# Scales spread over partitions by TensorE, x in four loads, fewer rounding operations

**Trace summary.** One profiled execution on the slowest core, in us unless ns is written; L12 is line 12 of the kernel. 1 busy time (PEld: TensorE's weight loads), 2 busy tenths in 40 slices (PEclk: granted clock), 3 DMA queues, 4 the chain that ended last, 5 costly groups with the idle time before them and its releaser, 6 DMA issues.

```text
span 1670.7 us, 33688 instructions
## 1 busy us (share of the span) xinstructions
PE 1628.3 (97%) x9948; PEld 1381.6 (83%) x9948; DVE 1250.4 (75%) x2256; ACT 1012.5 (61%) x1987; POOL 810.0 (48%) x512
## 2 busy tenths in 40 slices
PE   5699999999999999999999999999999999999999
PEld 4488888888888888888888888888888888888887
DVE  4878884888758885688847887488865888578873
ACT  4467763677437773577626775377734776367751
POOL 3736760466405762166603765056730767136650
PEclk9799999999999999999999999999999999999999
DMA  6154422243303432143212443033420443123411
GB/s 187 41 150 109 119 58 47 78 123 99 83 13 102 118 93 59 32 123 100 81 47 68 122 110 83 0 108 100 115 60 22 122 110 83 47 62 104 128 43 50
DMA packets 96894, 142.04 MB, mean 85 GB/s; under 512 B 36209, under 2 KB 36337, under 8 KB 96753
## 3 DMA queue, kind: packets, MB, share of 16 engines
q1 hardware_dynamic: 96160, 141.26, 31.4%
q10 hardware_dynamic: 720, 0.62, 0.1%
HBM read 136.50 MB, written 5.34 MB: 85 GB/s over the span
## 4 chain that ended last, share of the span: by engine, by line
PE 93%; DVE 4%; DMA 1%; ACT 1%; issue 1%; SPq 0%; DVEq 0%; ACTq 0%
PE ps L848 45%; PE ps L1032 21%; PE ps L999 7%; PE ps L988 6%; PE ps L975 6%; PE ps L963 4%; DVE y_lo L807 1%; PE ps L867 1%; PE ps L1016 1%; DVE b_T L621 1%; PE ps L899 0%; DMA acc<-x_dram 0%; PE ps L858 0%; DMA pair_vectors<-ys 0%; ACT b_T L414 0%
## 5 line engine op out<-in xcount | busy, mean ns | idle before, releaser
L310 POOL TENSOR_TENSOR w_lo<-w_raw,w_hi 128x512 fp32r<-128x512 f32 x150 | 195.4, 1306 | 687.9 <-ACT w_hi L410 669.2
L848 PE MATMUL ps<-xn_hi,w_hi 128*128 128x512 f32 x1184 | 481.4, 407 | 0.0
L848 PE MATMUL ps<-xn_hi,w_lo 128*128 128x512 f32 x1184 | 463.3, 391 | 0.0
L848 PE MATMUL ps<-xn_lo,w_hi 128*128 128x512 f32 x1184 | 462.0, 390 | 0.0
L520 ACT ACTIVATE ps<-rows,vec 128x128 f32<-128x128 f32 x1024 | 308.9, 353 | 76.4 <-DVE ys L795 45.2
L848 PEld LDWEIGHTS ps<-xn_hi,w_lo 128*128 128x128 f32 x1184 | 222.6, 188 | 49.2
L848 PEld LDWEIGHTS ps<-xn_hi,w_hi 128*128 128x128 f32 x1184 | 223.5, 189 | 40.9 <-issue 1.4
L848 PEld LDWEIGHTS ps<-xn_lo,w_hi 128*128 128x128 f32 x1184 | 223.7, 189 | 40.0
L807 DVE TENSOR_TENSOR y_lo<-ys,y_hi 128x512 fp32r<-128x512 f32 x128 | 105.5, 829 | 166.9 <-ACT y_hi L560 166.9
L560 ACT ACTIVATE y_hi<-ys 128x512 fp32r<-128x512 f32 x128 | 78.9, 629 | 220.3 <-PE ps L1032 219.6
L1032 PE MATMUL ps<-wo_hi,y_hi 128*128 128x512 f32 x512 | 203.2, 397 | 5.3 <-DVE y_lo L807 5.3
(11 more groups left out here) (136 smaller groups left out, 2424.0 us busy)
## 6 DMA issues: line engine op xcount, KB each, us to landing
w_raw<-w_in_dram SPq DMA_DIRECT2D x148, 256.0 KB, 3.3
yoff<-exp_cumsum SPq DMA_DIRECT2D x128, 224.0 KB, 3.6
rows<-cumsum_rows SPq DMA_DIRECT2D x64, 256.0 KB, 3.7
wo_raw<-w_out_dram SPq DMA_DIRECT2D x64, 256.0 KB, 2.7
rows<-cumsum_rows SPq DMA_DIRECT2D x64, 192.0 KB, 3.9
rows<-cumsum_rows SPq DMA_DIRECT2D x64, 128.0 KB, 3.9
rows<-cumsum_rows SPq DMA_DIRECT2D x64, 64.0 KB, 4.1
pair_vectors<-ys SPq DMA_DIRECT2D x1, 2112.0 KB, 6.5
```

Of the source, the lines that this page charges most:

```text
L310: eng.tensor_tensor(w_lo[slot][:, :], w_raw[slot][:, :], w_hi[slot][:, :].bitcast(F32), ALU.subtract).then_inc(lo_ready[slot], 1)
L848: ins = eng.matmul(dst[:, h, :], w[slot][:, kt * P:(kt + 1) * P], a[:, kt, h * HALF:(h + 1) * HALF], start=(kt == 0 and n == 0), stop=(kt ...
```

**Old kernel.**

| what | before |
|---|---|
| time, median of 3 runs | 1671.98 us (1671.05 to 1673.25) |
| the profiled execution: its own time, its span | 1672.45 us, 1670.7 us |
| busy share PE / DVE / ACT / POOL | 97% / 75% / 61% / 48% |
| TensorE waits for normalised x at line 876 | 18.1 us, once |
| TensorE waits for dt at line 908 | 15.3 us, once |
| last tile of x has landed, by the chain of waits | 12.46 us |
| line 606, reciprocal of 128x8 | 0.20 us |
| projections of dt and of the first x block, by the chain of waits | 24.24 to 35.24 us |

**Reference program.**

```python
x = hidden_states                       # (1, 1024, 512)
xn = layernorm(x)
out = x + attn(xn) + ffn(xn)

def ffn(x, weight, bias, weight_scale, weight_zp):      # weight 512x512, groups of 32 inputs
    w_g = weight.reshape(out_ch, in_ch // 32, 32)
    q = clip(round(w_g / weight_scale + weight_zp), 0, 15)
    dq = ((q - weight_zp) * weight_scale).reshape(out_ch, in_ch)
    return x @ dq.T + bias

def attn(x):                            # a Mamba-2 mixer: 128 heads of 64, 8 groups, state 128
    gate, xBC, dt = split(x @ in_proj_w.T)
    xBC = silu(conv4(xBC) + conv_b)
    dt = softplus(dt + dt_bias)
    y = chunked_state_space_scan(xBC, dt, -exp(A_log)) + D * x
    y = groupwise_rmsnorm(y * silu(gate)) * norm_w
    return y @ out_proj_w.T
```

**Change tried.** The 16 rows of scales, zero points and inverse scales are spread over the partitions by TensorE: a 0/1 matrix `pick` of 16x512, built on GpSimd, is multiplied with the 16x512 rows, 12 full-precision matmuls in all, and ScalarE copies each result from PSUM. The reciprocal now works on 16 partitions of 512 columns and not on 128 of 64. x comes in four loads of 512 KB instead of eight, and the first two blocks of w_in follow behind x on the queue of SyncE. Rounding takes two operations on ScalarE for each tile, and one on VectorE that clips at 15 and subtracts the zero point; GpSimd then only multiplies by the scale. The order of these operations on all engines is changed, and two waits of SyncE move into the loop. A memset of `sqs` moves from VectorE to GpSimd.

```diff
@@ -104,6 +103,8 @@
         ffn_z = bg[:, :, :].rearrange("p t (k o) -> p (t k) o", o=HID)
         ffn_s = xc[:, :, :].rearrange("p t (k o) -> p (t k) o", o=HID)
         ffn_inv = rows[:, :, :, :, :].rearrange("p b h c i -> p b (h c i)")
+        zp_raw, scale_raw = yoff[0:QG, 0:HID], yoff[0:QG, HID:]
+        pick, inv_raw = sqs[0:QG, 0:HID], sqs[0:QG, HID:]
 
 
         ps = ctx.enter_context(nc.psum_tensor("ps", [P, 8, HALF], F32))
@@ -115,19 +116,22 @@
         def ffn_ps(i):
             return ps[:, 4 + i % 4, :]
 
+        def scale_ps(n):
+            return ps[:, n, :] if n < 2 * KT else ps[:, 2 + n % 2, :]
+
         fa, ft, fn, fy = flat(ps_a), flat(ps_t), flat(ps_n), flat(ps_y)
 
 
         ecs_d = nc.dram_tensor("exp_cumsum", [HEADS, SEQ], F32, kind="Internal").ap()
         acs_d = nc.dram_tensor("cumsum_rows", [SUB, HEADS, NCH, SP_ROWS], F32, kind="Internal").ap()
-        inv_d = nc.dram_tensor("inverse_scales", [HID // QUANT_GROUP, HID], F32, kind="Internal").ap()
         vec_d = nc.dram_tensor("pair_vectors", [P, PAIRS * VEC], F32, kind="Internal").ap()
 
 
-        x_in = [sem(f"x_in{i}") for i in range(8)]
+        x_in = [sem(f"x_in{i}") for i in range(4)]
         dt_in, par_in, bias_in = sem("dt_in"), sem("par_in"), sem("bias_in")
-        raw_scale_in, inv_ready, inv_out = sem("raw_scale_in"), sem("inv_ready"), sem("inv_out")
-        inv_in, zp_in, scale_in, ffn_in = sem("inv_in"), sem("zp_in"), sem("scale_in"), [sem(f"ffn_in{kt}") for kt in range(KT)]
+        raw_scale_in, raw_zp_in, inv_ready = sem("raw_scale_in"), sem("raw_zp_in"), sem("inv_ready")
+        pick_ready, scale_spread, scale_kept = sem("pick_ready"), sem("scale_spread"), sem("scale_kept")
+        ffn_in = [sem(f"ffn_in{kt}") for kt in range(KT)]
         raw_in = [sem(f"raw_in{s}") for s in range(2)]
         cpar_in = [sem(f"cpar_in{s}") for s in range(2)]
         vec_in = [sem(f"vec_in{s}") for s in range(2)]
@@ -177,10 +181,11 @@
 
         @block.sync
         def _(sp):
-            sp.dma_start(inv_raw[:, :], q_scale.rearrange("g (a o) -> (g a) o", o=INV_W)).then_inc(raw_scale_in, 16)
+            sp.dma_start(scale_raw, q_scale).then_inc(raw_scale_in, 16)
+            sp.dma_start(zp_raw, q_zp).then_inc(raw_zp_in, 16)
             x_tiles = x.rearrange("(i p) k -> p i k", p=P)
-            for i in range(8):
-                sp.dma_start(acc[:, i, :], x_tiles[:, i, :]).then_inc(x_in[i], 16)
+            for i in range(4):
+                sp.dma_start(acc[:, 2 * i:2 * i + 2, :], x_tiles[:, 2 * i:2 * i + 2, :]).then_inc(x_in[i], 16)
 
             def load_w(slot, row, after=None):
 
@@ -198,23 +203,12 @@
             def load_ffn(kt):
                 sp.dma_start(ffn_w[kt], w_ffn[kt * P:(kt + 1) * P, :]).then_inc(ffn_in[kt], 16)
 
-            def load_scales(dst, src, landed):
-
-                by_block = src.rearrange("(k j) o -> j k o", k=KT)
-                for j in range(P // QUANT_GROUP):
-                    rows_j = slice(j * QUANT_GROUP, (j + 1) * QUANT_GROUP)
-                    sp.dma_start(dst[rows_j, :, :], by_block[j].unsqueeze(0).to_broadcast([QUANT_GROUP, KT, HID])).then_inc(landed, 16)
-
-            load_ffn(0)
-            sp.wait_ge(inv_out, 16)
-            load_scales(ffn_inv, inv_d, inv_in)
-            load_scales(ffn_z, q_zp, zp_in)
+            load_w(0, DT0)
+            load_w(1, X0)
+            for kt in range(KT):
+                load_ffn(kt)
             load_w(0, B0, 1)
             load_w(1, C0, 1)
-            load_ffn(1)
-            load_scales(ffn_s, q_scale, scale_in)
-            load_ffn(2)
-            load_ffn(3)
             load_cpar(0, 0)
             load_cpar(1, PAIRS)
             sp.dma_start(cpar_c[:, :], conv_par[bass.ds((PAIRS + GROUPS) * P, P), :]).then_inc(cpar_in[0], 16)
@@ -243,8 +237,6 @@
             sp.wait_ge(dt_act, 7)
             sp.dma_start(vec_d, tt).then_inc(scratch_out, 16)
 
-            sp.wait_ge(scratch_out, 16 * (SUB + 2))
-            sp.wait_ge(mask_step, 7)
             with sp.Fori(0, GROUPS) as g:
                 with sp.Fori(0, PPG // 2) as pp:
                     for par in range(2):
@@ -254,9 +246,12 @@
                         load_w(0, q + Z0, slot_no(g, p))
                         load_cpar((1 + par) % 2, (q + 1), conv_no(g, p) - 1)
 
+                        sp.wait_ge(scratch_out, 16 * (SUB + 2))
+
                         sp.wait_ge(res_added, START + q)
                         sp.dma_start(vec[par][:, :], vec_d[:, bass.ds(q * VEC, VEC)]).then_inc(vec_in[par], 16)
 
+                        sp.wait_ge(mask_step, 7)
                         sp.wait_ge(e_ready, START + q * 2)
                         load_rows(q)
 
@@ -293,6 +288,13 @@
             eng.memset(quant_bias[:, 0:1], -ROUND).then_inc(mask_step, 1)
             eng.memset(quant_bias[:, 1:2], QUANT_MAX).then_inc(mask_step, 1)
             eng.memset(after[:, :], 1.0).then_inc(mask_step, 1)
+            eng.memset(pick, 1.0).then_inc(pick_ready, 1)
+            pool.wait_ge(pick_ready, 1)
+            eng.affine_select(out=pick, in_=pick, compare_op=ALU.is_ge, fill=0.0, base=0,
+                              pattern=[[1, HID]], channel_multiplier=-QUANT_GROUP).then_inc(pick_ready, 1)
+            pool.wait_ge(pick_ready, 2)
+            eng.affine_select(out=pick, in_=pick, compare_op=ALU.is_ge, fill=0.0, base=QUANT_GROUP - 1,
+                              pattern=[[-1, HID]], channel_multiplier=QUANT_GROUP).then_inc(pick_ready, 1)
             pool.wait_ge(mask_step, 6)
             eng.affine_select(out=ident[:, :], in_=ident[:, :], compare_op=ALU.not_equal, fill=1.0, base=0,
                               pattern=[[-1, P]], channel_multiplier=1).then_inc(const_ready, 1)
@@ -310,51 +312,45 @@
                 eng.tensor_tensor(w_lo[slot][:, :], w_raw[slot][:, :], w_hi[slot][:, :].bitcast(F32),
                                   ALU.subtract).then_inc(lo_ready[slot], 1)
 
-            split_lo(0, 0, True)
-            split_lo(1, 0, True)
-
-
             def quantise(kt):
                 w = ffn_w[kt]
                 pool.wait_ge(ffn_in[kt], 16)
-                pool.wait_ge(inv_in, KT * 16)
+                pool.wait_ge(scale_kept, KT + kt + 1)
                 eng.tensor_tensor(w, w, ffn_inv[:, kt, :], ALU.mult).then_inc(ffn_quant, 1)
                 pool.wait_ge(ffn_quant, kt * 2 + 1)
-                pool.wait_ge(zp_in, KT * 16)
                 eng.tensor_tensor(w, w, ffn_z[:, kt, :], ALU.add).then_inc(ffn_quant, 1)
 
-            def dequantise(kt):
+            def rescale(kt):
                 w = ffn_w[kt]
-                if kt < 2:
-                    pool.wait_ge(ffn_round, kt * 4 + 4)
-                else:
-                    pool.wait_ge(ffn_clip, (kt - 2) * 2 + 2)
-                eng.tensor_tensor(w, w, ffn_z[:, kt, :], ALU.subtract).then_inc(ffn_deq, 1)
-                pool.wait_ge(ffn_deq, kt * 2 + 1)
-                pool.wait_ge(scale_in, KT * 16)
+                pool.wait_ge(ffn_clip, kt + 1)
+                pool.wait_ge(scale_kept, 2 * KT + kt + 1)
                 eng.tensor_tensor(w, w, ffn_s[:, kt, :], ALU.mult).then_inc(ffn_deq, 1)
 
             def ffn_low(kt):
                 w = ffn_w[kt]
                 ks = slice(kt * HID, (kt + 1) * HID)
                 pool.wait_ge(ffn_hi, kt + 1)
-                pool.wait_ge(ffn_deq, kt * 2 + 2)
                 eng.tensor_tensor(wo_lo[:, ks], w, wo_hi[:, ks].bitcast(F32), ALU.subtract).then_inc(ffn_lo, 1)
 
             quantise(0)
+            split_lo(0, 0, True)
+            split_lo(1, 0, True)
             quantise(1)
+            quantise(2)
+            quantise(3)
             split_lo(0, 1)
             split_lo(1, 1)
-            quantise(2)
-            quantise(3)
-            pool.wait_ge(ffn_quant, 8)
+            rescale(0)
+            rescale(1)
+            ffn_low(0)
+            ffn_low(1)
+            rescale(2)
+            rescale(3)
+            ffn_low(2)
+            ffn_low(3)
             eng.memset(rows[:, :, :, :, :], FAR).then_inc(mask_step, 1)
-            dequantise(0)
-            dequantise(1)
-            dequantise(2)
-            dequantise(3)
-            for kt in range(KT):
-                ffn_low(kt)
+            pool.wait_ge(vec_turned, 1)
+            eng.memset(sqs[:, :], 0.0).then_inc(sqs_clear, 1)
 
             pool.wait_ge(ln_step, 30)
             pool.wait_ge(bias_in, 16)
@@ -419,49 +415,53 @@
                 act.wait_ge(taps, (no + 1) * 6 - early)
                 eng.activation(dst[:, :], dst[:, :], ACT.Silu).then_inc(conv_done, 1)
 
-            for slot, row in ((0, DT0), (1, X0)):
-                nc.scalar.dma_start(w_raw[slot][:, :], w_in[row * P:(row + 1) * P, :]).then_inc(raw_in[slot], 16)
             nc.scalar.dma_start(dtb[:, :], dt_bias).then_inc(dt_in, 16)
             nc.scalar.dma_start(a_row[:, :], a_log.rearrange("h o -> o h").to_broadcast([P, HEADS])).then_inc(dt_in, 16)
-            act.wait_ge(inv_ready, 1)
```

(99 more changed lines are left out.)

**Estimate beforehand.** TensorE was taken to bound the kernel (97% busy), so only the opening could pay: projections end 37.7 us instead of 35.2, yet the first FFN tile starts 6.3 us earlier and keeps that, giving 1665.5 us, range 1661 to 1670.5.

**After the run.** The edit hardly moved the run time (+0.43%).

| what | before | changed |
|---|---|---|
| time, median | 1672.17 us (6 runs, 1671.05 to 1673.25) | 1678.83 us (6 runs, 1677.12 to 1681.62) |
| ratio to before, 95% interval | | 1.0043 (1.0031 to 1.0054) |
| the profiled execution: its own time, its span | 1672.45 us, 1670.7 us | 1681.62 us, 1679.9 us |

The kernel became slower by 6.7 us, where 6.5 us less had been forecast; 1678.83 lies outside the range of 1661 to 1670.5. The profiled execution of the changed kernel was the slowest of its six, 2.8 us above their median, so distances read from its trace come out somewhat larger than those of the medians: the two profiled executions lie 9.2 us apart, the medians 6.7 us.

A forecast was written before the change was run, and what follows sets the result against it.

The forecast's parts named there:

- account of dt: Opening, on ScalarE and VectorE: fewer rounding operations and clips ahead of dt, so dt ends at about 52.5 us instead of 58.6.
- the stretch ahead of dt: Opening up to the end of the first projections: they were to end at about 37.7 us instead of 35.2.
- I count 1 us gained: Before the transposes: earlier x, mostly eaten by a scale reciprocal of some 3.3 us, still gains 1 us.
- partly quicker, since GpSimd is less busy: The three VectorE operations that end dt, about 2.18 us each before, were estimated to end at about 52.5 us.
- the four late spreading matmuls: On TensorE after the transposes: four of the 12 spreading matmuls delay the second projection by 3.4 us.
- eight spreading matmuls: On TensorE before the transposes: eight of 12, priced at 1.72 us for two, fall where it idled 18.1 us.
- 6.3 + 2.5 = 8.8 us: First FFN tile 6.3 us earlier, at about 60.5 us, although the projections end at about 37.7 us instead of 35.2.
- strongest way to be slower: In the pair loop: two more SyncE waits at an assumed 0.1 us lose 12.8 us over 64 pairs, about 1678 us; doubted.
- The loads hoisted over a wait: Between first FFN tile and loop: gain nothing, as ScalarE waited for the last FFN sum, not rows, until 97.62 us.
- The reciprocal of the scales: On VectorE ahead of the statistics: with 512 columns per partition it takes some 3.3 us.
- a fall between spreading and transposes: On TensorE in the opening: its clock falls again there, costing 1 to 2 us; a smaller way to be slower.

**Why the prediction was wrong.**

The forecast was 6.5 us faster, the kernel became 6.7 us slower. Its account of dt was right, its account of the stretch ahead of dt was not.

**The main cause: GpSimd's work now falls on VectorE's normalisation of x and stretches it from 3.74 to 10.34 us.** Before the change GpSimd had split the first two blocks of w_in by 9.4 us and then waited for repeated loads of the scales until 19.77 us; the eight normalising operations ran from 16.06 to 19.80 at 0.47 us each. In the changed kernel those blocks of w_in are split late, since ScalarE rounds them only behind its copies of the scales and the square root, and the scales are there early; GpSimd splits and quantises without a pause from 19.0 to 29.9 us, and the same eight operations take 10.34 us, 1.29 us each. With a single wait added that holds GpSimd back, behind its first quantisation, until x is normalised, the changed kernel took 1671.13 us instead of 1678.83: 7.7 us, more than the whole loss. Conversely, with seven throwaway additions on GpSimd in that stretch the unchanged kernel took 1679.06 us instead of 1672.33, and the eight operations 11.23 us. The Trainium skill (SBUF — State Buffer, "Who interferes with whom") states the rule behind it: VectorE and GpSimd share a pair of SBUF ports that one instruction holds to its end while the other fully blocks, and `tensor_scalar` can be among the instructions that take it. The traces agree: 1.29 us per normalising operation beside GpSimd operations of 1.3 to 1.45 us, which alone take 1.26 us. How the two engines take turns is not resolved by the traces.

**The step that failed.** The forecast said that the projections end at about 37.7 us instead of 35.2. They ended at 53.4. The term "I count 1 us gained" for the stretch up to the transposes stands for most of it; it contained a reciprocal on VectorE and earlier loads, but put at nothing what GpSimd would do to VectorE once its splits came late and its scales early, and what the spreading would do to the square root. The forecast even used the contention one step later, in "partly quicker, since GpSimd is less busy". Summed by the trace, the 18.2 us are:

- the transposes end 10.2 us later (34.40 instead of 24.24). Of this the square root gives 3.3 us (18.25 instead of 14.94), the last small operation before the normalisation 1.1 us (1.23 instead of 0.17 us, beside GpSimd's splits), and the rest, 5.8 us, comes from the slow normalisation, of which only four tiles stood ahead of the transposes before, while now the second half of the transposes waits for all eight;
- the four late spreading matmuls take 3.71 + 1.91 = 5.6 us; 3.4 us were forecast at full speed;
- the projections take 7.70 + 5.69 = 13.4 us instead of 10.93, 2.5 us more, since TensorE came out of the transposes at half speed.

Most of the last two went with the first: with GpSimd held back, the first two late spreads fell to 1.91 us and the projections to 5.66 + 5.69 us. These 3.8 us are read from the slowest of the changed kernel's six executions, and the others may have lost less. What exactly let TensorE reach or keep full speed stays open. In the unchanged kernel with added GpSimd work the transposes were broken up as well (two stretches of 3.65 us, 1.9 us apart), and the 48 projection matmuls directly behind them ran in 10.91 us, at full speed. With the root moved ahead of the copies, two spreads over 16 partitions stood between: they ran at full speed (1.95 us), and then the granted clock fell to 0.50 from 33 to 36 us, so that the first 24 projection matmuls took 7.30 us. The spreads are suspect in both kernels; that they are the reason is not shown.

**The square root behind the spreading.** The forecast let eight spreading matmuls fall into TensorE's idle 18 us and priced them at 0.86 us each, so that nothing waited for them. They took 1.75 us each, and ScalarE, in program order, copies their results before it takes the root of the variance. With the root moved ahead of the last four copies the kernel took 1675.71 us, 3.1 us less. With the matmuls over 128 partitions, the last four of the first eight at full speed, it took 1675.79 us, but there the root came only 1.8 us earlier, and most of the gain lay behind the transposes. With both the root moved and GpSimd held back the kernel took 1668.22 us, and then the change is 0.24% faster than the kernel before.

**What was right.** The chain from the first projections to the FFN was forecast to give back 6.3 + 2.5 = 8.8 us, and gave 18.2 - 9.25 = 8.9 us: the first exponential no longer waits for eight rounding operations, the last two clips no longer stand ahead of dt, and the three operations that end dt took 1.24 us each instead of 2.18, which the forecast had allowed for in part. The kernel before with the shorter rounding alone took 1665.25 us, 6.9 us (ratio 0.9956) less. That it lies below 1668.22 us shows that even with its two obstacles removed the rest of the change, above all the new way of bringing the scales, costs about 3 us more than what it replaces. The four late spreads, 1.91 us a pair, are the visible part of it; that they account for it is argued, not shown.

**Also right, or without weight.** Behind the first FFN tile both kernels need the same 1603.8 to 1603.9 us: the two waits that moved into SyncE's loop cost nothing. The forecast's strongest way to be slower priced them at 12.8 us and named about 1678 us; that this lies next to the measured 1678.83 is chance. The loads hoisted over a wait gave nothing, as forecast. Of the 1 us that earlier x was to gain there came 0.2 us: the reciprocal of the variance was ready at 14.70 us instead of 14.90. The reciprocal of the scales took 3.34 us, as estimated. The clock was not the forecast's problem in the form that it named, a fall between spreading and transposes for 1 to 2 us; TensorE had not risen to full speed at all during the first eight spreads, and the half speed behind the transposes was no term of the forecast.

**What to carry to other kernels.**

When a change lets an engine start earlier, ask which neighbour ran undisturbed because that engine was idle. GpSimd operations that overlapped VectorE operations from SBUF to SBUF nearly tripled the latter here (10.34 us instead of 3.74), so early background work on GpSimd belongs behind short VectorE stretches that others wait for. And a copy that waits for a slow producer must not stand ahead of a short operation on the critical path of the same in-order engine. Work that is put into an idle stretch of TensorE should be priced by rows at half speed too: here it took 1.75 us a matmul and not 0.86.

**What the runs showed of the hardware.**

- VectorE's `tensor_scalar` of 128x512 in fp32, SBUF to SBUF, took 0.47 us alone and 1.29 to 1.40 us beside GpSimd operations of 128x512; a `tensor_tensor` of only 128x8 took 1.23 us instead of 0.17, and in the kernel that spreads over 128 partitions a `tensor_scalar` of 128x8 took 1.19 us. GpSimd's own operations were stretched less, from 1.26 to 1.32 to 1.45 us. Subtractions that read one operand from PSUM were not stretched (0.69 us beside GpSimd's splits, in the kernel with GpSimd held back, as without them).
- Eight fp32 matmuls of 512 columns over 16 partitions ran at 1.75 us each for 14 us without a gap, half of full speed, while the windows view gave a granted clock of 1.00, the level of 2.4 GHz. Over 128 partitions, same columns and order, starting 2.1 us later, the first four took 1.67 us each in the mean and the second four 0.90 us. So the profile's granted clock did not show this state; the length of an instruction did. In the changed kernel the windows from 4 to 12 us read (start:end, length, busy time of PE, PEld, DVE, ACT and POOL, granted clock, DMA share, GB/s):

```profile
4.00:8.00 4.00, 4.00 (x5) 1.42 (x5) 1.93 (x1) 1.19 (x2) 0.28 (x2) 1.00 0.82 288
8.00:12.00 4.00, 4.00 (x6) 1.66 (x5) 3.63 (x6) 1.76 (x4) 0.00 (x0) 1.00 1.05 395
```

- Once TensorE was at full speed, two spreads over 16 partitions took 1.91 us together in the chain of waits, two over 128 partitions 1.72 us.
- The Trainium skill (TensorE: Matmul & The Clock Gate, "What's actually happening") states that the throttled state is the default and that activity releases it; the rows agree for transposes (with the root moved ahead, 16 of them took 3.65 us and the next 16 took 1.97 us) and for matmuls over 128 partitions (1.67 us, then 0.90 us), and show work that did not release it, the eight matmuls over 16 partitions above.
